# Mixture-of-experts results: scattered by choice and token instead of gathered

## The edit

- Each row scattered to `xd` takes one more element: a number, in a padded row of 132 elements, that says where the result of this token and choice belongs. GpSimd writes that number into all rows once for each choice (`places`), so the scatters now run over all tokens of the first choice, then the second, with a wait for the first half to land between them.
- After a block's transposed rows are copied, VectorE takes the block's 256 numbers into a small tile `to` (three buffers). GpSimd scatters the block's results, two indirect transfers of 128 rows, to their places in `yd`; the stores by SyncE are gone. `Y` has three buffers instead of two.
- The 256 gathers are gone. SyncE loads the results with plain transfers, two for each group of 512 tokens.
- The places in `yd` of layer 1 are zeroed first (8 more transfers of 1 MB, and two more for the wider rows). The experts of layer 1 run after sequence 19 instead of 16, and the last combinations are spread over the 13 steps behind it instead of 15.

```diff
 def expert_rows(e, m, s, x, n):
...
-    def store(i):
-        e.wait_ge(s.y, x.base + i + 1)
-        e.dma_start(x.yr[i], x.Y[i % 2][:]).then_inc(Y[i % 2], 16)
...
+def load_results(e, m, s, g):
+    if g >= 3:
+        e.wait_ge(s.comb, g - 2)
+    for k in range(2):
+        e.dma_start(m.YG[g % 3][:, :, k, :], m.yk0[k][:, 4 * g:4 * g + 4, :]).then_inc(s.yg[g % 3], 16)
...
 def scatter_rows(e, m, xd, sem, i, k):
     e.indirect_dma_start(out=xd, out_offset=bass.IndirectOffsetOnAxis(ap=m.slots[:, k, i:i + 1], axis=0),
-                         in_=m.XN[:, i, :], in_offset=None).then_inc(sem, 16)
+                         in_=m.XNp[:, i, 0:C + 1], in_offset=None).then_inc(sem, 16)
+
+def places(e, m, s, x, choice, upto):
+    e.tensor_scalar(m.place, m.row[:, 0:NT], float(x.n * SL + choice * T), None, ALU.add).then_inc(s.placed, 1)
+    e.wait_ge(s.placed, upto)
+
+def expert_results(e, m, s, x, n):
+    for i in range(x.n):
+        to = m.to[i % 3]
+        e.wait_ge(s.to, x.base + i + 1)
+        e.wait_ge(s.y, x.base + i + 1)
+        for t in range(2):
+            e.indirect_dma_start(out=x.yd, out_offset=bass.IndirectOffsetOnAxis(ap=to[:, t:t + 1], axis=0),
+                                 in_=x.Y[i % 3][:, t, :], in_offset=None).then_inc(s.Y[n][i % 3], 16)
...
 def gpsimd_program(e, m, s):
...
-                    e.indirect_dma_start(out=m.YG[g % 3][:, c, k, :], out_offset=None, in_=m.yd0,
-                                         in_offset=bass.IndirectOffsetOnAxis(ap=m.gslot[:, k, 4 * g + c:4 * g + c + 1], axis=0)
-                                         ).then_inc(s.yg[g % 3], 16)
...
+        if t == MOE_AFTER:
+            e.wait_ge(s.zero_y, 128)
+            expert_results(e, m, s, m.x1, 1)
...
 def expert_dve(e, m, s, x, n, bias):
...
     def turned(i):
...
         e.tensor_copy(x.XG[i % 2][:], m.PS[6 + i % 2][:, 0:SL]).then_inc(s.xg, 1)
+        e.wait_ge(s.X[n][i % x.NXB], 16 * (i // x.NXB + 1))
+        if i >= 3:
+            e.wait_ge(s.Y[n][i % 3], 32 * (i // 3))
+        e.tensor_tensor(m.to[i % 3][:], x.X[i % x.NXB][:, :, C], m.row[:, 2 * i:2 * i + 2], ALU.max).then_inc(s.to, 1)
 
     def result(i):
...
-        if i >= 2:
-            e.wait_ge(s.Y[n][i % 2], 16 * (i // 2))
-        e.tensor_tensor(x.Y[i % 2][:], m.PS[4 + i % 2][:, 0:SL].rearrange("p (t c) -> p t c", t=2),
+        if i >= 3:
+            e.wait_ge(s.Y[n][i % 3], 32 * (i // 3))
+        e.tensor_tensor(x.Y[i % 3][:], m.PS[4 + i % 2][:, 0:SL].rearrange("p (t c) -> p t c", t=2),
                         bcast(bias(i), 1, 2), ALU.add).then_inc(s.y, 1)
 
     turned(0)
     for i in range(x.n):
         if i + 1 < x.n:
             turned(i + 1)
         if i >= 1:
             result(i - 1)
     result(x.n - 1)
```

More of the change, by code:

```diff
@@ L24 @@
 NEG = -1.0e30
+ROW = 132
 NU = NB * 6
 NG = NT // 4
-KEPT = 20
+KEPT = 22
 NF = 3
-MOE_AFTER = 16
+MOE_AFTER = 19
 ROUTED_BY = [3, 4, 5, 6]
@@ L61, in scatter_steps @@
         for _ in range((1, 1, 2, 1, 0, 0)[u % 6]):
-            if n < 2 * NT:
-                steps.setdefault(u, []).append((n // 2, n % 2))
+            if n < 2 * NT and (n != NT or u % 6 == 0):
+                steps.setdefault(u, []).append((n % NT, n // NT))
                 n += 1
     while n < 2 * NT:
-        steps.setdefault(NU, []).append((n // 2, n % 2))
+        steps.setdefault(NU, []).append((n % NT, n // NT))
         n += 1
@@ L89, in scatter_slots @@
     for t in range(4, MOE_AFTER + 1):
-        upto = min(10 * (t - 3), 2 * NT)
-        slots[t] = [(k // 2, k % 2) for k in range(n, upto)]
+        upto = min(8 * (t - 3), 2 * NT)
+        slots[t] = [(k % NT, k // NT) for k in range(n, upto)]
         n = upto
[L93 to L101, removed]
+    assert n == 2 * NT
     return slots
 def pairs_combined(t):
-    return [p for p, c, r in gather_slots().get(t - 1, []) if c == 3 and r == 1]
+    first = MOE_AFTER + 1
+    return [p for p in range(NP) if first + p * (NB + 1 - first) // NP == t]
 class Order:
@@ L148, in memory @@
     m.PB = [ps[:, 1024 + 1024 * k:2048 + 1024 * k] for k in range(2)]
[L149 to L152, removed]
+    m.xd0 = nc.dram_tensor("xd0", (NX0 * SL, ROW), F32, kind="Internal").ap()
+    m.xd1 = nc.dram_tensor("xd1", (NX1 * SL + 2 * T, ROW), F32, kind="Internal").ap()
+    m.yd0 = nc.dram_tensor("yd0", (NX0 * SL + 2 * T, C), F32, kind="Internal").ap()
+    m.yd1 = nc.dram_tensor("yd1", (NX1 * SL + 2 * T, C), F32, kind="Internal").ap()
+    m.yr0, m.yr1 = m.yd0[NX0 * SL:, :], m.yd1[NX1 * SL:, :]
+    m.yk0, m.yk1 = (y.rearrange("(k i p) c -> k p i c", p=P, k=2) for y in (m.yr0, m.yr1))
     m.x1d = nc.dram_tensor("x1d", (T, C), F32, kind="Internal").ap().rearrange("(i p) c -> p i c", p=P)
@@ L155, in memory @@
     m.ov = out.rearrange("(i p) c -> p i c", p=P)
-    m.XN = sb("XN", [P, NT, C])
+    m.XNp = sb("XN", [P, NT, ROW])
+    m.XN = m.XNp[:, :, 0:C]
+    m.place = m.XNp[:, :, C]
+    m.to = [sb(f"to{k}", [P, 2], I32) for k in range(3)]
     m.XTp = sb("XT", [P, T + 16])
@@ L163, in memory @@
     m.identb = sb("identb", [P, P], BF16)
-    small = m.small = sb("small", [P, 160])
+    small = m.small = sb("small", [P, 302])
     m.slots = sb("slots", [P, 2, NT], I32)
-    m.gslot = sb("gslot", [P, 2, NT], I32)
     m.wgt = sb("wgt", [P, 2, NT])
@@ L181, in memory @@
     m.eoff = small[:, 146:154]
+    m.row = small[:, 160:302]
     m.mk = [small[:, 154 + j:155 + j] for j in range(4)]
@@ L226, in memory @@
     x.W = [sbx(es, f"W0_{k}", [P, 2, 512]) for k in range(5)]
-    x.X = [sbx(es, f"X0_{k}", [P, 2, C]) for k in range(6)]
+    x.X = [sbx(es, f"X0_{k}", [P, 2, ROW]) for k in range(6)]
     x.XG = [sbx(es, f"XG0_{k}", [P, SL]) for k in range(2)]
     x.HH = [sbx(es, f"HH0_{k}", [P, 4, SL]) for k in range(2)]
-    x.Y = [sbx(es, f"Y0_{k}", [P, 2, C]) for k in range(2)]
+    x.Y = [sbx(es, f"Y0_{k}", [P, 2, C]) for k in range(3)]
     x.xr = m.xd0[0:NX0 * SL, :].rearrange("(i t p) c -> i p t c", p=P, t=2)
-    x.yr = m.yd0.rearrange("(i t p) c -> i p t c", p=P, t=2)
+    x.yd = m.yd0
     m.H = [sbx(es, f"H{k}", [P, 4, 512]) for k in range(2)]
@@ L294, in memory @@
     x = m.x1 = Mem()
-    x.n, x.base, x.NWB, x.NXB = NX1, NX0, 2, 4
+    x.n, x.base, x.NWB, x.NXB = NX1, NX0, 2, 6
     x.W = [sbx(bt, f"W1_{k}", [P, 2, 512]) for k in range(2)]
-    x.X = [sbx(bt, f"X1_{k}", [P, 2, C]) for k in range(4)]
+    x.X = [sbx(bt, f"X1_{k}", [P, 2, ROW]) for k in range(6)]
     m.b1s, m.b2s = sbx(bt, "b1s", [P, E, 4]), sbx(bt, "b2s", [P, E, C])
     bt.close()
-    xn_words = m.XN[:].rearrange("p i c -> p (i c)")
+    xn_words = m.XNp[:].rearrange("p i c -> p (i c)")
     def carver():
@@ L318, in memory @@
     x.HH = [carve([4, SL]) for k in range(2)]
-    x.Y = [carve([2, C]) for k in range(2)]
+    x.Y = [carve([2, C]) for k in range(3)]
     x.xr = m.xd1[0:NX1 * SL, :].rearrange("(i t p) c -> i p t c", p=P, t=2)
-    x.yr = m.yd1.rearrange("(i t p) c -> i p t c", p=P, t=2)
+    x.yd = m.yd1
     carve = carver()
@@ L338, in semaphores @@
     s.const, s.upb, s.sw, s.zero, s.w0, s.c1, s.bb = (sem("l_" + n) for n in ("const", "upb", "sw", "zero", "w0", "c1", "bb"))
+    s.zero_y, s.placed, s.to = (sem(n) for n in ("l_zero_y", "placed", "to"))
     s.x = [sem(f"l_x{k}") for k in range(8)]
@@ L353, in semaphores @@
     s.W = [[sem(f"l_W{n}_{k}") for k in range((5, 2)[n])] for n in range(2)]
-    s.X = [[sem(f"l_X{n}_{k}") for k in range((6, 4)[n])] for n in range(2)]
-    s.Y = [[sem(f"l_Y{n}_{k}") for k in range(2)] for n in range(2)]
+    s.X = [[sem(f"l_X{n}_{k}") for k in range(6)] for n in range(2)]
+    s.Y = [[sem(f"l_Y{n}_{k}") for k in range(3)] for n in range(2)]
     s.sup, s.hact, s.sdown = (sem(n) for n in ("sup", "hact", "sdown"))
@@ L396, in load @@
     def load(i):
-        if i >= x.NXB:
-            e.wait_ge(s.turn, x.base + i - x.NXB + 1)
+        k = i - x.NXB
+        if k >= 0:
+            e.wait_ge(s.turn, x.base + k + 1)
+            e.wait_ge(s.to, x.base + k + 1)
         e.dma_start(x.X[i % x.NXB][:], x.xr[i]).then_inc(X[i % x.NXB], 16)
-    def store(i):
-        e.wait_ge(s.y, x.base + i + 1)
-        e.dma_start(x.yr[i], x.Y[i % 2][:]).then_inc(Y[i % 2], 16)
     for i in range(4):
@@ L409, in expert_rows @@
     for i in range(x.n):
-        if i >= 1:
-            store(i - 1)
         if n == 0 and 1 <= i < x.n - 4:
@@ L415, in expert_rows @@
             load(i + 4)
-    store(x.n - 1)
-    e.wait_ge(Y[0], 16 * ((x.n + 1) // 2))
-    e.wait_ge(Y[1], 16 * (x.n // 2))
+    for k in range(3):
+        e.wait_ge(Y[k], 32 * len(range(k, x.n, 3)))
 def second_weights(e, m, s, w):
@@ L434, in load_rows, with load_last @@
     e.dma_start(m.XB[g % 5][:], m.xv[:, 4 * g:4 * g + 4, :]).then_inc(s.xb[g % 5], 16)
+def load_results(e, m, s, g):
[3 more added lines that the diff above has]
+        e.dma_start(m.YG[g % 3][:, :, k, :], m.yk0[k][:, 4 * g:4 * g + 4, :]).then_inc(s.yg[g % 3], 16)
+def load_last(e, m, s, p):
+    z = p % NF
+    if p >= NF:
```

(66 more changed lines are left out.)

## What the kernel has to compute

```python
# layer 0                                    # layer 1
xn = layernorm(x)                            xn = layernorm(x)
s = attention0(xn)   # causal product        s = attention1(xn)   # strided + local softmax
top, idx = top_k(sigmoid(xn @ gate + b), 2)  top, idx = top_k(softmax(xn @ wg), 2)
eo = gelu(xn @ up[e] + b) @ down[e] + b      eo = relu(xn @ w1[e] + b1) @ w2[e] + b2   # 2048 rows an expert at most;
y = 0.1 * (shared(xn) + sum_k w_k * eo[k])   y = sum_k w_k * valid_k * eo[k]           # the rest is not valid
y = y / (max|y| + 1e-6)
x = x + s * silu(y)                          x = x + s * silu(y)
```

## The kernel as it stood

| | |
|---|---|
| median of 3 runs (lowest to highest) | 1838.9 us (1832.31 to 1845.48) |
| the profiled execution: its time, and its span | 1836.95 us, 1835.6 us |
| busy share of the span: PE, DVE, ACT, POOL | 92%, 55%, 53%, 42% |
| shares of the chain that ended last: PE, DVE, POOL, issue, DMA | 73%, 8%, 6%, 6%, 3% |
| on that chain: L1631, L1622, L614 (gathers of layer 0) | 12%, 12%, 4% |
| mean granted TensorE clock | 0.959 of full speed |

### Its profile

One profiled execution on the slowest core, in us unless ns is written; L12 is line 12 of the kernel. 1 busy time (PEld: TensorE's weight loads), 2 busy tenths in 40 slices (PEclk: granted clock), 3 DMA queues, 4 the chain that ended last, 5 costly groups with the idle time before them and its releaser, 6 DMA issues.

```text
span 1835.6 us, 49007 instructions
## 1 busy us (share of the span) xinstructions
PE 1682.0 (92%) x19496; PEld 1213.1 (66%) x19496; DVE 1002.8 (55%) x2007; ACT 971.6 (53%) x1763; POOL 763.1 (42%) x810
## 2 busy tenths in 40 slices
PE   6788899999998999999989769999989999999996
PEld 5444444444444899999667646666669999966664
DVE  7666866666666122211478756655542112168886
ACT  1344566666665444444433235676754444466774
POOL 3132566666666000000777810377740000066664
PEclk9799999999999999999998858999999999999999
DMA  9300110000001777776233310011112232223222
GB/s 346 158 2 1 58 46 23 23 23 23 23 23 32 204 219 230 228 231 179 66 100 108 84 49 2 20 49 47 49 52 82 84 95 81 75 75 82 76 78 72
DMA packets 173279, 160.42 MB, mean 87 GB/s; under 512 B 20736, under 2 KB 141696, under 8 KB 171008
## 3 DMA queue, kind: packets, MB, share of 16 engines
q1 hardware_dynamic: 152752, 120.25, 21.5%
q0 software_dynamic: 16384, 33.59, 6.4%
q10 hardware_dynamic: 3920, 3.46, 0.7%
HBM read 96.66 MB, written 60.56 MB: 86 GB/s over the span
## 4 chain that ended last, share of the span: by engine, by line
PE 73%; DVE 8%; POOL 6%; issue 6%; DMA 3%; ACT 3%; SPq 1%; DVEq 0%; POOLq 0%; ACTq 0%
PE ps L1631 12%; PE ps L1622 12%; PE ps L1428 10%; PE ps L1454 5%; POOL s_YG L614 4%; PE ps L1396 4%; PE ps L1524 4%; PE ps L1555 4%; PE ps L1581 3%; PE ps L1585 3%; PE ps L1397 3%; PE ps L1564 2%; PE ps L1528 2%; ACT s_PX L753 2%; DMA s_X<-xd 2%
## 5 line engine op out<-in xcount | busy, mean ns | idle before, releaser
L1294 DVE TENSOR_TENSOR s_PP<-ps,s_S 128x1024 f32<-128x1024 f32 x192 | 235.0, 1224 | 142.9 <-PE ps L1428 108.0
L689 ACT ACTIVATE s_S<-ps 128x1024 f32<-128x1024 f32 x192 | 196.6, 1024 | 208.1 <-PE ps L1428 208.1
L516 POOL DMA_INDIRECT xd<-s_XN,s_slots x256 | 247.7, 968 | 95.3 <-issue 65.0
L653 POOL DMA_INDIRECT s_XN<-yd,s_gslot x128 | 130.7, 1021 | 322.6 <-DMA yd<-s_XN 248.7
L614 POOL DMA_INDIRECT s_YG<-yd,s_gslot x128 | 126.4, 988 | 316.4 <-DMA yd<-s_Y 278.5
L1428 PE MATMUL ps<-s_QM,s_KK 32*128 32x512 f32 x1536 | 226.0, 653 | 25.4 <-issue 24.4
L1166 DVE TENSOR_REDUCE s_RS<-ps 128x8 f32<-128x1024 f32 x128 | 150.8, 1220 | 134.7 <-PE ps L1528 134.2
L753 ACT ACTIVATE s_PX<-ps,s_scl 128x1024 f32<-128x1024 f32 x128 | 135.6, 1110 | 150.5 <-PE ps L1564 150.5
L532 POOL TENSOR_SCALAR_AFFINE_SELECT s_S<-s_S 128x1024 f32<-128x1024 f32 x128 | 139.7, 1091 | 164.4 <-ACT s_S L689 164.3
L768 ACT ACTIVATE s_HH<-ps,s_LG 128x256 f32<-128x256 f32 x284 | 125.5, 473 | 140.5 <-PE ps L1622 140.5
L768 ACT ACTIVATE s_XN<-ps,s_b1s 128x256 f32<-128x256 f32 x256 | 113.3, 473 | 130.5 <-PE ps L1622 122.9
(11 more groups left out here) (213 smaller groups left out, 3021.9 us busy)
## 6 DMA issues: line engine op xcount, KB each, us to landing
s_W<-in_up_w SPq DMA_DIRECT2D x71, 256.0 KB, 3.0
s_W<-in_down_w SPq DMA_DIRECT2D x71, 256.0 KB, 3.0
s_X<-xd SPq DMA_DIRECT2D x135, 128.0 KB, 3.1
xd<-s_zero SPq DMA_DIRECT2D x16, 1024.0 KB, 16.9
yd<-s_Y SPq DMA_DIRECT2D x71, 128.0 KB, 2.7
yd<-s_XN SPq DMA_DIRECT2D x64, 128.0 KB, 1.8
s_DBt<-in_down_b SPq DMA_DIRECT2D x71, 64.0 KB, 3.4
s_XN<-in_x SPq DMA_DIRECT2D x8, 512.0 KB, 8.3
```

The costliest lines, as they stand in the source:

```text
L516: e.indirect_dma_start(out=xd, out_offset=bass.IndirectOffsetOnAxis(ap=m.slots[:, k, i:i + 1], axis=0), in_=m.XN[:, i, :], in_offset=None) ...
L689: e.mul(m.S1[u % 3][:], m.PA, 1.0 / 64.0).then_inc(s.ev1, 1)
L1294: e.tensor_tensor(m.PP[u % 4][:], m.PB[u % 2], m.S1[u % 3][:], ALU.mult).then_inc(s.prod, 1)
```

## A guess before measuring

The prediction took a loop through the scatter as the bound, 5.2 us a block in layer 0 and 4.35 in layer 1: 1839 - 40 + 35 + 97 + 5, about 1936 us, lowered to 1920, from 1845 to 1985.

## Timing with the edit

The kernel now needs 11.4% more time.

The changed kernel takes 2051.03 us (median of 10 runs, 2042.31 to 2057.66) against 1840.04 us of the kernel before on the same chips: a ratio of 1.1144, 95% interval 1.112 to 1.1169. The profiled execution has a span of 2055.4 us, 219.8 us more than the 1835.6 us before.

The account below looks back on a forecast made before the run.

Parts of the forecast that it names:

- this loop: Expert blocks: result, two scatter issues, landing, copy into `to`, next result; 4.25 us against 3.80, costing +35 us in layer 1, +97 in layer 0.
- three buffers act as one: Expert blocks: `turned(i+1)` waits for block i-2's scatter and `result(i-1)` stands behind it, so the loop takes 4.25 us against 3.80.
- the copy into `to` and the hand-overs: Expert blocks, from one result to the next: the copy and the waits between engines, estimated at about 0.3 us.
- The other two terms: Expert blocks: first indirect issue with its gap, 0.96 + 0.30 = 1.26 us, and the result itself, 0.425 us.
- the landing in layer 0: Layer 0's experts: second scatter's 2.25 us from start to landing, with 0.9 us added; the loop takes 5.2 us.
- The blocks before: Kernel before, TensorE-limited expert stages: 272/71 = 3.83 us a block in layer 0, 243/64 = 3.80 in layer 1.
- The gathers' removal: End of layer 0: gathers hold TensorE back, whose own work lies 28 us below the 191; gain put at 40 us.
- layer 1's gathers: Layer 1: the gathers run beside a full TensorE, so nothing was given for removing them.
- The rest: Extra zeroes, the wait between the scatter halves and the denser last combinations: perhaps 5 us added.
- may suffer less: Landing of the scatters: it may be slowed less than assumed, so about 1936 us was lowered to 1920.
- The prediction's way to a faster kernel: Layer 0's scatters land fast, loop costs 30 us a layer, end of layer 0 and last sequences gain 75; faster 0.13.

## Looking back

### Why the prediction was right and where it was wrong

The main cause is shown. In the changed kernel VectorE waits, ahead of writing a block's result, until the scatter of the block before has landed, only because the instruction that takes a later block's places stands in between and reuses a buffer; so scatters and results of neighbouring blocks follow one another instead of overlapping. A block takes 6.18 us instead of 3.76 in layer 0 and 4.96 instead of 3.70 in layer 1, which is 169.5 + 79.6 = 249 us. With six instead of three buffers for the places, and nothing else changed, the kernel took 1807.5 us instead of 2051 and the steps 3.78 and 3.70 us; with the three buffers kept and the places taken behind the result, it took 1814.2 us.

- The prediction said that this loop binds and makes both expert stages slower, and that three buffers act as one. That was right, in mechanism and sign. It forecast 1920 us, from 1845 to 1985; the kernel took 2051.03, above the range, because terms of the loop were mis-sized.
- The step that failed first is "the copy into `to` and the hand-overs, about 0.3 us, estimated". In one step of the trace the copy takes 0.13 us of the loop, and from the end of VectorE's result to GpSimd's first issue 0.76 us pass: 0.6 us more a block, in 133 steps some 79 us. The other two terms held: 1.27 us from the first issue to the second (forecast 1.26) and 0.42 us for the result. No row stood behind the estimate, and a term that is paid once a block needed one.
- The second is the landing in layer 0: forecast 2.25 + 0.9 = 3.15 us, measured 3.58 in the step that the trace was read in and 3.67 in the median, some 30 to 36 us over the stage. In layer 1 the landing was near its forecast, 2.33 against 2.25. The reason given, DMA engines 0.73 busy, is not what the runs showed. In the changed kernel they were 0.45 busy; with the weights cut to a 128th, 0.22, and a block still took 6.10 us. Only with the copy of the output bias to 128 partitions cut as well did the landing of a block's second scatter fall, from 3.65 to 2.58 us, and the block to 5.12. What a copy of the bias does beside full weights was not measured apart.
- The blocks before were taken as 3.83 and 3.80 us, from windows that held some work at their edges; between results they are 3.76 and 3.70, which is 11 us.
- The gathers' removal was put at 40 us. The stretch from layer 0's last result to the second attention's first division fell by 50.0 us, and GpSimd's work in it from 148.67 to 30.98 us. Nothing was given for layer 1's gathers, and the trace shows no gain there: the divisions of that stretch, one for each sequence, stand mostly 14.37 us apart before and after.
- The rest was put at 5 us and reads 20. 9.6 us of it lie ahead of layer 0's first result; in the profiles of all kernels with the scatters, which hardly differ up to there, that result starts between 607.8 and 617.6 us, so this may be no cost of the change. 10.3 us lie behind layer 1's experts (196.6 + 3 x 14.37 - 229.4), and 8.6 of them between layer 1's last result and the next division, 26.4 us (1858.84 to 1885.20) where it was 17.8 (1606.19 to 1623.95). There the loads of the results start only when the last scatter has landed, VectorE waits for them ahead of the first two combinations, and TensorE's next product waits 7.15 us for a reduction that stands behind these on VectorE. By the timeline, then, the end of layer 1's experts costs one more wait that holds up what stands behind it in order; the prediction did not look for it:

```profile
1869.66 0.88 DVE L1227 TENSOR_SCALAR s_XN<-s_XN,s_wgt 128x128 f32<-128x128 f32 x4 [6.51 <-DMA s_XN<-yd]
1873.63 0.87 DVE L1227 TENSOR_SCALAR s_XN<-s_XN,s_wgt 128x128 f32<-128x128 f32 x4 [2.04 <-DMA s_XN<-yd]
1876.95 2.09 PE L1575 MATMUL ps<-s_Q,s_KS 32*128 32x128 f32 x32 [7.15 <-DVE s_RS L1182]
```

- The sum came to 1936 us and was then lowered to 1920 because the landing "may suffer less". That was a guess in one direction with no row behind it.

The prediction's way to a faster kernel, 1824 us, wanted scatters that land fast in layer 0 and a gain of 75 us elsewhere. Neither came: the scatters landed late, and even without the loop (six buffers) the kernel is 33 us faster than before (1807.5 against 1840.5), not more.

The Trainium skill, Perfetto Trace Analysis, section Optimization Strategy, says that the same gap repeating on the engine that should be saturated can mean too few buffers. The trace agrees: TensorE, busy 318.88 of 433 us over layer 0's experts, was busy 260.98 of 264 us with six buffers. But with three buffers and the wait moved behind the result it was busy 264.23 of 271 us, so the count was not the only cure.

### What to carry to other kernels

Where one engine works in order, a wait for a buffer holds everything behind it: for each wait ask which instruction stands next, and whether the wait's release depends on the one before; if so, the whole chain is paid once a block, although there are several buffers. Size such a loop by a measured hand-over of each engine in it, since what is paid every block is multiplied by the number of blocks. The cure was cheap and could be in the order alone: instead of 2051 us, 1814.2 us with one instruction moved, 1807.5 us with three more buffers of 1 KB.

### What the runs showed of the hardware

- From the end of a VectorE result to the start of the indirect transfer on GpSimd that waited for it, 0.75 to 0.76 us passed in both layers; between two indirect issues in a row, 0.30 us.
- A scatter of 128 rows of 512 bytes landed 2.2 us after its start in layer 1 and 3.7 us in layer 0 (medians). Few bytes took part in this: taking away most of the weights, 132 to 54 GB/s, left the block at 6.10 us, and taking the 64 KB copy of one bias row to 128 partitions as well brought it to 5.12 us. The Trainium skill, DMA: Bandwidth & Descriptors, section Anatomy of one DMA, gives about 2.0 us and the bytes over 436 GB/s for a transfer issued by GpSimd, an estimate of 2.15 us for these 64 KB; the landings of layer 1 agree, those of layer 0 do not.
- The mean granted TensorE clock over layer 0's experts, 0.99 of the 2.4 GHz level before, was 0.92 with a step of 6.18 us and 1.00 with 5.12 us and with 3.78 us. It did not set the time: over all blocks of the changed kernel VectorE stood idle 11.0 us, in 5 places, for TensorE ahead of the results, against 626.0 us for scatters ahead of the places.
